# Three pieces of hand-written order moved in a transformer layer with routed experts

## The chip, the cores and the metric

The kernel runs on one core of a Trainium2 chip. The time is device time in microseconds (us) of one execution; the kernel before took 610.46 us (median of 3 runs, 609.15 to 611.83).

## The reference, cut to what matters

The input is x, 4 x 512 token numbers. What is computed (float32, cut):

```python
h = emb[x] + positions                                   # B=4 batches, T=512 rows, C=256
h = h + attn(layernorm(h))                               # 16 heads, latent size 32, causal softmax
h = h + moe(layernorm(h))

def moe(x):                                              # 16 experts, 4 chosen per row
    tidx, tw = route(x)                                  # scores, 2 of 4 groups, then 4 experts
    hid = silu(x @ gate[e].T) * (x @ up[e].T)            # for each expert e, inner size 128
    routed = sum over chosen e of tw * (hid @ down[e].T)
    shared = silu(x @ sh_gate.T) * (x @ sh_up.T) @ sh_down.T    # 2 shared experts, every row
    return routed + shared
```

## The kernel before, in words

**Order.** Each engine runs one stream of instructions. All streams are cut from one list of named pieces, which `attention_pieces` (L103) and `moe_pieces` (L188) write; each engine walks the list and does its own part of every piece (`STAGES`, L1606), with semaphores between the engines. So the place of a piece in the list sets the order on every engine and on every DMA queue: SP's queue carries loads and stores (its pieces are kload, qload, maxT, zero, xnorm of the tail, xload, down and store), POOL's carries indirect DMAs beside POOL's arithmetic, ACT's carries the loads of expert weights.

**Attention.** There are 16 groups g, four heads each, four groups to a batch b; phase is g % 4. The loop at L124 lays out, for group g, the main pieces: 11 max tiles of the next group (PE multiplies q and k into one of two banks, L697, L700; DVE reduces the bank to row maxima, L983) and 10 score tiles of this group (PE L719, L723; exp on ACT, L837), with values pieces (PE L738). After the last max tile PE transposes the row maxima (maxT, L706), DVE copies them (L991) and SP's DMA puts them into the q stack; the next group's scores wait for that. Beside the main pieces `spread_over` (L93) puts extras at a fraction of the group: projections with rotary tables (rope: PE L667, DVE L964; rope_sum and rope_parts on POOL, L572 and L579), latq (PE L679), vproj and cproj (PE L757), transposes of normed rows (xT), routing (route, 8 parts on DVE, L1040 to L1110), and the norm of a later batch:

- stats: DVE bn_stats and bn_aggr (L923, L929), then rstd on POOL (L550, L552)
- xnorm: four DVE instructions over SBUF rows (L945), kind norm1 into xn, kind tail into xrow
- bias: four POOL additions (L567), which wait for xnorm; embed: one POOL addition of positions for a batch (L527)

The norm for batch b + 2 stands in phase 3 of batch b, xnorm at 0.70 of the group. Its reader is xT in phase 0 of batch b + 1, at 0.25. Batch 1's own norm stands at 0.68 of the first stretch of max tiles and is not touched.

**Experts.** Rows are scattered to DRAM by expert (scatter, POOL L1376), in two chunks of two batches. A routed unit ("R", c, q) loads two tiles of 128 such rows (xload, SP L1396); a shared unit ("S", t) loads one tile t of 128 rows (SP L1390) and runs both shared experts on it. There are 48 routed and 16 shared units, in the order of `UNITS` (L47), where the shared ones are last: units 48 to 63. Unit n goes through xcols (transposes PE L1405; xb_hi ACT L1417; xb_lo DVE L1425), gate_up (12 matmuls, L1475; silu ACT L1484; product DVE L1489), hidden (transposes PE L1495; hidr_hi ACT L1502; hidr_lo DVE L1509) and down (6 matmuls, L1534). A routed unit's result is copied on ACT (L1546) and stored by SP (L1556); a shared unit's is added to the rows by DVE (L1567). Every fourth routed unit reads a table of expert offsets on PE first (L1432).

At the turn n of the loop in `moe_pieces` stand gate_up n, hidden n - 1, xcols n + 2, xload n + 5 and down n - 2. After gate_up and after down one entry of `chain` is taken: it brings batch 3 from the last attention group through projection, norm, routing and placement (place, DVE, small instructions over SBUF), so two entries a turn. gate_up 0 waits for the first xb_lo and, where it is a routed unit, for all 16 routed weights.

**Weights.** A set k is loaded on ACT's queue (stage, L1194), copied as its high part on ACT (weights, L1198), and the low part is a difference on DVE or POOL (L1202; POOL has k = 2, 5, 8, 11, 13, 15, 16, 17). Sets 16 and 17 lie where the last scores are, so they load only after these. Before, set k is expert k, and 16 and 17 are the shared experts; the stage pieces of 16 and 17 are in the chain's second entry, their weights pieces in the sixth and seventh.

**Sums.** When a place p (tiles 0 to 7, 8 to 11, 12 to 15) has its results in DRAM, gather t brings the four results of each row with four indirect DMAs on POOL's queue (L1583), into one of two buffers; gather t waits for combine t - 2. combine t is four DVE instructions that add them with their weights (L1597). A store follows when down and combine of the tile are both done.

```python
        for p, first, at in ((0, CH_UNITS + 2, CH_UNITS + 3), ...
            if n == first:
                pieces += [("gather", t) for t in range(tile, tile + tiles)]
            m, odd = divmod(n - at, 2)
            if 0 <= m < tiles and not odd:
                pieces.append(("combine", tile + m))
```

So gathers stand at n = 26, 42 and 50; the first combines at n = 27, 45 and 53, then every second turn.

Of the kernel before, what the change touches and what calls it, by code (L numbers as in the profile page):

```python
# [46 lines left out]
UNITS = [("R", c, q) for c in range(NCH) for q in range(CH_UNITS)] + [("S", t) for t in range(B * NT)]  # L47
# [55 lines left out]
def attention_pieces():  # L103
# [20 lines left out]
    for g in range(NG):  # L124
# [20 lines left out]
        if phase == 3 and b + 2 < B:  # L145
            extras += [(0.02, ("stats", "norm1", b + 2, 0)), (0.49, ("stats", "norm1", b + 2, 1)),
                       (0.70, ("xnorm", "norm1", b + 2)),
                       (0.80, ("bias", b + 2, 0)), (0.90, ("bias", b + 2, 1))]
            if b + 3 < B:
                extras.append((0.73, ("embed", b + 3)))  # L150
# [37 lines left out]
def moe_pieces():  # L188
# [3 lines left out]
    chain = [[("renorm", g)], [("stage", k) for k in range(NE, NX)] + [("pos", 1), ("place", 1, 0)],  # L192
             [("yT", b, 0), ("yT", b, 1)], [("place", 1, 1)],
             [("cproj", b, 0)], [("cproj", b, 1), ("weights", NE)],
             [("stats", "tail", b, 0), ("stats", "tail", b, 1), ("weights", NE + 1)], [("place", 1, 2)],
# [9 lines left out]
    pieces = [("xcols", 1), ("xload", 3), ("xload", 4)]  # L205
    added, summed, stored = set(), set(), 0
    for n in range(NU + 2):
# [17 lines left out]
        for p, first, at in ((0, CH_UNITS + 2, CH_UNITS + 3),  # L225
                             (1, FIRST_R[1] + FIRST_TILES // 2 + 2, FIRST_R[1] + FIRST_TILES // 2 + 5),
                             (2, LAST_R + 3, LAST_R + 6)):
            tile, tiles = PLACES[p]
            if n == first:
                pieces += [("gather", t) for t in range(tile, tile + tiles)]  # L230
# [3 lines that stand above are left out]
                summed.add(tile + m)  # L234
# [21 lines left out]
def build_program(nc, io):  # L256
# [4 lines left out]
    with ExitStack() as ctx:  # L261
# [864 lines left out]
        wex, wsh = wall[:, 0:NE, :], wall[:, NE:NX, :]  # L1126
# [60 lines left out]
        def act_stage(act, k):  # L1187
            if k == 0:
                wait_latents_done(act)
                wait_maxrow(act, NG - 2)  # L1190
            if k == EARLY_LOADS:
                wait_maxrow(act, NG - 1)
            wait_weights_room(act, k)
            nc.scalar.dma_start(weight_raw(k), io["experts"][k]).then_inc(w_in[k], 16)  # L1194
# [259 lines left out]
        def pe_gate_up(pe, n):  # L1454
# [3 lines left out]
            if n == FIRST_S:  # L1458
                wait_weights(pe, NX - 1)
# [3 lines left out]
            if kind == "R" and UNITS[n][2] == 0:  # L1463
                if UNITS[n][1] == 0:
                    wait_weights(pe, NE - 1)
# [280 lines left out]
```

## Time and profile before

| what | value |
|---|---|
| median of 3 runs | 610.46 us (609.15 to 611.83) |
| the profiled execution's own time | 612.14 us |
| its span, first to last instruction | 610.3 us |
| PE busy | 534.7 us, 88% |
| DVE busy | 428.3 us, 70% |
| ACT busy | 271.8 us, 45% |
| POOL busy | 260.2 us, 43% |
| mean granted TensorE clock | 0.908 |

Shares are of the span. Engines: PE is the matrix engine (PEld its weight loads), DVE the vector engine, ACT the scalar engine, POOL GpSimd, SP the engine that only issues DMAs; a q behind a name (SPq, ACTq) means a DMA issue. A granted clock of 1 is 2.4 GHz and of 0.5 is 1.2 GHz. The span and the execution's own time differ by what lies ahead of the first and behind the last instruction.

### The profile page before, as it was taken

The page shows a single profiled execution, that of the slowest core. Times are in us where ns is not written, and L with a number is a line of the kernel's source. Part 1 is how long each engine was busy: PE and PEld are TensorE (multiplying, and loading weights), DVE is VectorE, ACT ScalarE, POOL GpSimd, SP SyncE. Part 2 cuts the span into 40 slices and gives each one's busy share as a digit, 9 for nine tenths or more (in the row PEclk, how much of TensorE's full clock was granted, in tenths as well). Part 3 has the DMA queues.
Part 4 walks back from the last instruction along what each step waited for, and adds up shares of the span by engine and source line. Part 5 has one row for each costly group of instructions (what it writes and reads, how often), then busy time and mean ns, then how long its engine had stood idle before and what let it go on. Part 6 is the DMA issues. An engine that isn't in the chain of part 4 may idle for free.

```text
span 610.3 us, 11340 instructions
## 1 busy us (share of the span) xinstructions
PE 534.7 (88%) x3640; PEld 423.1 (69%) x3640; DVE 428.3 (70%) x949; ACT 271.8 (45%) x529; POOL 260.2 (43%) x250
## 2 busy tenths in 40 slices
PE   4867999979999779998997987588879987999997
PEld 3656665647767447775664664278879987999997
DVE  6676776685777776778868546958784436786795
ACT  2122345444453234453443335735646653666432
POOL 6825433370331250423306772505746036636660
PEclk9678799988998779999898857789999997999999
DMA  7359689789398568596894895425758666887772
GB/s 231 126 66 132 86 148 181 148 143 156 66 191 142 75 123 149 74 190 119 106 165 102 171 307 171 175 88 155 258 180 277 198 206 189 259 248 229 214 201 70
DMA packets 71895, 99.37 MB, mean 163 GB/s; under 512 B 8320, under 2 KB 51872, under 8 KB 71840
## 3 DMA queue, kind: packets, MB, share of 16 engines
q1 hardware_dynamic: 62336, 72.70, 56.5%
q0 software_dynamic: 6912, 18.88, 10.3%
q10 hardware_dynamic: 2592, 7.08, 3.4%
q8 instruction: 32, 0.52, 0.4%
q14 instruction: 23, 0.19, 0.1%
HBM read 35.58 MB, written 37.75 MB: 120 GB/s over the span
## 4 chain that ended last, share of the span: by engine, by line
PE 59%; DVE 20%; DMA 7%; issue 5%; POOL 4%; ACT 3%; SPq 1%; ACTq 0%; DVEq 0%; POOLq 0%
PE bank L1475 13%; PE bank L1534 6%; PE bank L667 6%; PE bank L697 5%; DVE rowmax L983 4%; PE bank L679 4%; PE bank L719 4%; PE bank L757 4%; PE bank L1405 4%; PE bank L738 4%; DVE prod L964 3%; POOL xg_dram L1376 2%; DMA qstack<-rowmaxT 2%; PE bank L1495 2%; PE bank L700 2%
## 5 line engine op out<-in xcount | busy, mean ns | idle before, releaser
L983 DVE TENSOR_REDUCE rowmax<-bank 128x1 f32<-128x512 f32 (+3 forms) x176 | 107.9, 635 | 54.0 <-PE bank L700 53.5
L837 ACT ACTIVATE probs<-bank 128x512 f32<-128x512 f32 x160 | 93.7, 599 | 90.5 <-PE bank L723 87.8
L572 POOL TENSOR_TENSOR prod<-prod 128x512 f32<-128x512 f32 x28 | 35.1, 1275 | 161.4 <-DVE prod L964 161.4
L1475 PE MATMUL bank<-wall,xb_hi 128*128 (+1 forms) x512 | 98.7, 291 | 5.3 <-DVE xb_lo L1425 4.4
L697 PE MATMUL bank<-kstack,qstack 96*128 96x512 f32 (+3 forms) x256 | 87.7, 403 | 4.8 <-DVE rowmax L983 3.6
L719 PE MATMUL bank<-qstack,kstack 97*128 97x512 f32 (+3 forms) x256 | 81.3, 387 | 6.7 <-DMA qstack<-rowmaxT 6.1
L1475 PEld LDWEIGHTS bank<-wall,xb_hi 128*128 128x128 f32 x512 | 82.0, 196 | 7.5 <-issue 7.2
L1376 POOL DMA_INDIRECT xg_dram<-xrow,slot x64 | 63.8, 997 | 46.1 <-DVE slot L1329 27.6
L1475 PE MATMUL bank<-wall,xb_lo 128*128 (+1 forms) x256 | 73.6, 288 | 0.0
L697 PEld LDWEIGHTS bank<-kstack,qstack 96*128 96x128 f32 x256 | 47.8, 213 | 24.8 <-DVE rowmax L983 15.4
L1484 ACT ACTIVATE hs<-bank 128x256 f32<-128x256 f32 x64 | 24.6, 384 | 72.2 <-PE bank L1475 72.1
L1534 PE MATMUL bank<-wall,hidr_hi 128*128 (+1 forms) x256 | 54.7, 307 | 0.3 <-issue 0.3
L1489 DVE TENSOR_TENSOR hs<-bank,hs 128x256 f32<-128x256 f32 x64 | 26.9, 420 | 40.0 <-ACT hs L1484 39.9
L719 PEld LDWEIGHTS bank<-qstack,kstack 97*128 97x128 f32 x256 | 47.6, 210 | 10.5 <-DMA qstack<-rowmaxT 7.4
L1583 POOL DMA_INDIRECT xn<-y_dram,slot x32 | 31.1, 972 | 48.0 <-issue 32.3
L1475 PEld LDWEIGHTS bank<-wall,xb_lo 128*128 128x128 f32 x256 | 50.3, 197 | 0.0
L738 PE MATMUL bank<-probs,val 128*32 128x256 f32 (+3 forms) x512 | 48.1, 475 | 2.3 <-ACT probs L837 2.3
L700 PE MATMUL bank<-masks 128*128 128x128 bf16 (+2 forms) x176 | 47.9, 272 | 0.0
L1425 DVE TENSOR_TENSOR xb_lo<-bank,xb_hi 128x512 fp32r<-128x512 f32 (+1 forms) x64 | 39.6, 619 | 10.7 <-ACT xb_hi L1417 10.5
L723 PE MATMUL bank<-masks 128*128 128x256 bf16 (+1 forms) x160 | 44.5, 278 | 0.0
L1534 PEld LDWEIGHTS bank<-wall,hidr_hi 128*128 128x128 f32 x256 | 40.1, 195 | 0.6 <-issue 0.4
L1405 PE MATMUL bank<-ident,xg 128*128 128x128 f32 x224 | 37.0, 284 | 2.4 <-DVE h_all L1018 1.2
(216 smaller groups left out, 1154.8 us busy)
## 6 DMA issues: line engine op xcount, KB each, us to landing
xg_dram<-zrow SPq DMA_DIRECT2D x48, 256.0 KB, 9.0
xg<-xg_dram SPq DMA_DIRECT2D x48, 256.0 KB, 2.9
y_dram<-ysb SPq DMA_DIRECT2D x48, 256.0 KB
qstack<-qlat_hi SPq DMA_DIRECT2D x32, 256.0 KB, 7.7
kstack<-krope_hi SPq DMA_DIRECT2D x64, 128.0 KB, 5.1
wraw<-in_experts ACTq DMA_DIRECT2D x18, 384.0 KB, 6.1
qstack<-qlat_lo SPq DMA_DIRECT2D x16, 256.0 KB, 9.3
kstack<-krope_lo SPq DMA_DIRECT2D x32, 128.0 KB, 4.7
```

The costliest lines, as they stand in the source:

```text
L697: nc.tensor.matmul(bank[:, col:col + width], qstack[g % NSTACK][0:96, h0 + h, i * P:(i + 1) * P], kstack[g % NSTACK][0:96, h0 + h, 0:width ...
L700: nc.tensor.matmul(diagonal, ident_b, mask_qk.unsqueeze(1).broadcast_to([P, heads, P]), start=False, stop=True).then_inc(mx_mm, 1)
L719: nc.tensor.matmul(bank[:, col:col + T - P * j], kstack[g % NSTACK][:, h, j * P:(j + 1) * P], qstack[g % NSTACK][:, h, j * P:T], start=(co ...
L723: nc.tensor.matmul(diagonal, ident_b, mask_kq.unsqueeze(1).broadcast_to([P, len(blocks), P]), start=False, stop=True).then_inc(st_mm, 1)
L738: mm = nc.tensor.matmul(pv_bank[32 * h:32 * h + 32, j * P:T], val[:, j, g % NGB * GH + h, :], probs[:, (g * ST_UNITS + u) % P_SLOTS, col:c ...
L837: nc.scalar.activation(probs[:, k % P_SLOTS, :], st_banks[k % 3][:], ACT.Exp, scale=SCORE_SCALE).then_inc(st_exp, 1)
L983: nc.vector.tensor_reduce(rowmax[:, h0:h0 + heads, i], mx_banks[k % 2][:, 0:heads * width].rearrange("p (h w) -> p h w", h=heads), AX_X, A ...
L1376: nc.gpsimd.indirect_dma_start(out=xg_dram[c], out_offset=bass.IndirectOffsetOnAxis(ap=slot[:, j:j + 1], axis=0), in_=xrow[b % 2][:, t % N ...
L1405: mm = nc.tensor.transpose(bank[:, cut:cut + P], xg[n % 3][:, k, c * P:(c + 1) * P], ident[:])
L1425: nc.vector.tensor_tensor(out, bank[:, 0:width], hi.bitcast(F32), ALU.subtract).then_inc(xb_lo, 1)
L1475: mm = nc.tensor.matmul(bank[:, k * GU:(k + 1) * GU], lhs, moving(n, k, first, offsets), start=(j == 0), stop=(j == len(terms) - 1))
L1534: mm = nc.tensor.matmul(out, lhs, moving(n, k, first, offsets_of[n]), start=(j == 0 and not (shared and k)), stop=(j == 2 and not (shared ...
```

## The change

The norm of batch b + 1 now stands in phase 0 of batch b (for b = 1 and 2): xnorm right after the group's first max tile, embed at 0.40, bias at 0.62 and 0.72. Its stats stay one group earlier, the second half at 0.40 instead of 0.49. The weight sets are loaded with the shared experts as k = 0 and 1 and the routed ones as k = 2 to 17; the stage pieces of 16 and 17 stand first in the expert part, their weights pieces in the chain's fifth and sixth entries. Four shared units run as units 0 to 3, the 48 routed ones as 4 to 51, the twelve other shared ones as 52 to 63; the first shared unit waits for k = 0 and 1 alone, the first routed one for all 18. Gathers stand at n = 30, 46 and 54, two turns behind the last unit that they need, as before; the first combines stand at n = 34, 50 and 58.

```diff
--- before.py
+++ after.py
@@ -44,7 +44,9 @@
 SLOT_TILES = CH_PAIRS // P + NE
 CH_UNITS = SLOT_TILES // 2
 NTHR = CH_TILES
-UNITS = [("R", c, q) for c in range(NCH) for q in range(CH_UNITS)] + [("S", t) for t in range(B * NT)]
+AHEAD = 4
+UNITS = ([("S", t) for t in range(AHEAD)] + [("R", c, q) for c in range(NCH) for q in range(CH_UNITS)]
+         + [("S", t) for t in range(AHEAD, B * NT)])
 PLACES = ((0, 2 * NT), (2 * NT, NT), (3 * NT, NT))
 FIRST_TILES = NT * TOPK + NE
 NU = len(UNITS)
@@ -143,11 +145,12 @@
         if phase == 0 and b + 1 < B:
             extras += [(0.25, ("xT", b + 1, 0)), (0.33, ("xT", b + 1, 1))]
         if phase == 3 and b + 2 < B:
-            extras += [(0.02, ("stats", "norm1", b + 2, 0)), (0.49, ("stats", "norm1", b + 2, 1)),
-                       (0.70, ("xnorm", "norm1", b + 2)),
-                       (0.80, ("bias", b + 2, 0)), (0.90, ("bias", b + 2, 1))]
-            if b + 3 < B:
-                extras.append((0.73, ("embed", b + 3)))
+            extras += [(0.02, ("stats", "norm1", b + 2, 0)), (0.40, ("stats", "norm1", b + 2, 1))]
+        if phase == 0 and 1 <= b < B - 1:
+            extras.append((0.01, ("xnorm", "norm1", b + 1)))
+            if b + 2 < B:
+                extras.append((0.40, ("embed", b + 2)))
+            extras += [(0.62, ("bias", b + 1, 0)), (0.72, ("bias", b + 1, 1))]
         if b >= 1:
             extras += [[(0.77, ("yT", b - 1, 0)), (0.95, ("yT", b - 1, 1))],
                        [(0.30, ("cproj", b - 1, 0)), (0.50, ("cproj", b - 1, 1)), (0.56, ("stats", "tail", b - 1, 0)),
@@ -189,10 +192,10 @@
 
 
     g, b = NG - 1, B - 1
-    chain = [[("renorm", g)], [("stage", k) for k in range(NE, NX)] + [("pos", 1), ("place", 1, 0)],
+    chain = [[("renorm", g)], [("pos", 1), ("place", 1, 0)],
              [("yT", b, 0), ("yT", b, 1)], [("place", 1, 1)],
-             [("cproj", b, 0)], [("cproj", b, 1), ("weights", NE)],
-             [("stats", "tail", b, 0), ("stats", "tail", b, 1), ("weights", NE + 1)], [("place", 1, 2)],
+             [("cproj", b, 0), ("weights", NE)], [("cproj", b, 1), ("weights", NE + 1)],
+             [("stats", "tail", b, 0), ("stats", "tail", b, 1)], [("place", 1, 2)],
              [("xnorm", "tail", b)], [("place", 1, 3)] + [("scatter", 1, m) for m in range(NT)],
              [("x2T", b, 0), ("x2T", b, 1)], [("place", 1, 4)],
              [("router", b)], [],
@@ -202,7 +205,7 @@
              [("pos", 2), ("place", 2, 0)],
              [("place", 2, 1)], [("place", 2, 2)],
              [("place", 2, 3)] + [("scatter", 2, m) for m in range(NT)], [("place", 2, 4)]]
-    pieces = [("xcols", 1), ("xload", 3), ("xload", 4)]
+    pieces = [("stage", k) for k in range(NE, NX)] + [("xcols", 1), ("xload", 3), ("xload", 4)]
     added, summed, stored = set(), set(), 0
     for n in range(NU + 2):
         early = n - 1 == LAST_R
@@ -222,9 +225,9 @@
             if UNITS[done][0] == "S":
                 added.add(UNITS[done][1])
         pieces += chain.pop(0) if chain else []
-        for p, first, at in ((0, CH_UNITS + 2, CH_UNITS + 3),
-                             (1, FIRST_R[1] + FIRST_TILES // 2 + 2, FIRST_R[1] + FIRST_TILES // 2 + 5),
-                             (2, LAST_R + 3, LAST_R + 6)):
+        for p, first, at in ((0, FIRST_R[1] + 2, FIRST_R[1] + 6),
+                             (1, FIRST_R[1] + FIRST_TILES // 2 + 2, FIRST_R[1] + FIRST_TILES // 2 + 6),
+                             (2, LAST_R + 3, LAST_R + 7)):
             tile, tiles = PLACES[p]
             if n == first:
                 pieces += [("gather", t) for t in range(tile, tile + tiles)]
@@ -1123,7 +1126,7 @@
         wraw = sb(raw_scope, "wraw", [P, NX, EXP_COLS])
         raw_scope.close()
         wall = sb(moe, "wall", [P, NX, EXP_COLS], F32R)
-        wex, wsh = wall[:, 0:NE, :], wall[:, NE:NX, :]
+        wsh, wex = wall[:, 0:NSH, :], wall[:, NSH:NX, :]
         xb = [pair(moe, f"xb{i}", [P, 2, NC, P]) for i in range(2)]
         hs = [sb(moe, f"hs{i}", [P, 2, I]) for i in range(2)]
         hidr = [pair(moe, f"hidr{i}", [P, 2, P]) for i in range(2)]
@@ -1191,7 +1194,7 @@
             if k == EARLY_LOADS:
                 wait_maxrow(act, NG - 1)
             wait_weights_room(act, k)
-            nc.scalar.dma_start(weight_raw(k), io["experts"][k]).then_inc(w_in[k], 16)
+            nc.scalar.dma_start(weight_raw(k), io["experts"][(k - NSH) % NX]).then_inc(w_in[k], 16)
 
         def act_weights(act, k):
             act.wait_ge(w_in[k], 16)
@@ -1456,13 +1459,13 @@
             pe.wait_ge(xb_hi, n + 1)
             pe.wait_ge(xb_lo, n + 1)
             if n == FIRST_S:
-                wait_weights(pe, NX - 1)
+                wait_weights(pe, NSH - 1)
             if n == 0:
                 pe.wait_ge(mx_red, NMX * NG)
                 pe.wait_ge(st_exp, ST_UNITS * NG)
             if kind == "R" and UNITS[n][2] == 0:
                 if UNITS[n][1] == 0:
-                    wait_weights(pe, NE - 1)
+                    wait_weights(pe, NX - 1)
                 pe.wait_ge(place_done, (1, len(PLACES))[UNITS[n][1]])
             if n >= 4:
                 pe.wait_ge(hid_ready, n - 3)
```

## Rows read from the trace of the kernel before

**Rows 1.** By stretch: us, five engines' busy (x count), clock, DMA share, GB/s

```profile
135.20:156.20 21.00, 20.40 (x122) 14.57 (x122) 11.60 (x20) 8.19 (x14) 2.71 (x4) 0.87 0.72 126
224.00:245.00 21.00, 20.41 (x122) 14.56 (x122) 12.09 (x23) 8.19 (x14) 1.18 (x1) 0.87 0.73 126
```

**Rows 2.** PE's waits: total us, times, longest

```profile
PE bank L706 <- DVE rowmax L983: 18.3, 8, 4.2
```

**Rows 3.** Timeline of DVE, last of PE, around batch 0's last group: start, us

```profile
62.55 1.37 DVE L945 TENSOR_SCALAR xn<-h_all,meanvar,rstd 128x256 f32<-128x256 f32 x4
...
128.66 5.22 DVE L945 TENSOR_SCALAR xn<-h_all,meanvar,rstd 128x256 f32<-128x256 f32 x4 [0.53 <-POOL rstd L552]
...
140.56 1.29 DVE L983 TENSOR_REDUCE rowmax<-bank 128x1 f32<-128x512 f32 x2 [4.65 <-PE bank L700]
...
135.22 0.37 PE L706 MATMUL bank<-ident,rowmax 128*16 128x128 f32 x1 [3.97 <-DVE rowmax L983]
```

**Rows 4.** Timeline of POOL, DVE and PE, end of batch 1's last group

```profile
217.05 2.57 POOL L579 TENSOR_TENSOR krope_lo<-prod,krope_hi 128x512 fp32r<-128x512 f32 x2
...
217.26 3.15 DVE L945 TENSOR_SCALAR xn<-h_all,meanvar,rstd 128x256 f32<-128x256 f32 x4
...
224.00 0.37 PE L706 MATMUL bank<-ident,rowmax 128*16 128x128 f32 x1 [4.20 <-DVE rowmax L983]
```

**Rows 5.** Chain of waits behind batch 0's stop: start, us, what

```profile
137.03 2.86 PE bank L757 x12
...
143.16 1.49 PE bank L757 x12
```

**Rows 6.** Start of the experts: DVE, PE, POOL timelines; one DMA issue row

```profile
394.61 1.27 DVE L1425 TENSOR_TENSOR xb_lo<-bank,xb_hi 128x512 fp32r<-128x512 f32 x2
...
396.32 0.79 PE L1475 MATMUL bank<-wall,xb_hi 128*128 x2 [4.37 <-DVE xb_lo L1425]
...
416.06 0.40 PE L1475 MATMUL bank<-wall,xb_hi 128*128 x2
...
418.76 1.84 POOL L1202 TENSOR_TENSOR wall<-wraw,wall 128x768 fp32r<-128x768 f32 x1
...
419.05 2.68 DVE L945 TENSOR_SCALAR xrow<-h_all,meanvar,rstd 128x256 f32<-128x256 f32 x4
...
wraw<-in_experts ACTq DMA_DIRECT2D x18, 384.0 KB, 6.1
```

**Rows 7.** Timelines of PE, POOL and DVE around the first gathered sum

```profile
484.54 0.38 PE L1495 MATMUL bank<-ident,hs 128*128 128x128 f32 x2
...
495.96 0.38 PE L1495 MATMUL bank<-ident,hs 128*128 128x128 f32 x2
...
507.04 0.66 PE L1495 MATMUL bank<-ident,hs 128*128 128x128 f32 x2 [5.09 <-DVE hidr_lo L1509]
...
515.43 0.38 PE L1495 MATMUL bank<-ident,hs 128*128 128x128 f32 x2
...
499.46 0.95 POOL L1583 DMA_INDIRECT xn<-y_dram,slot  x1 [0.30 <-issue]
...
506.55 0.94 POOL L1583 DMA_INDIRECT xn<-y_dram,slot  x1 [1.01 <-DVE h_all L1597]
...
504.23 2.04 DVE L1597 SCALAR_TENSOR_TENSOR h_all<-xn,w,h_all 128x256 f32<-128x256 f32 x4 [5.95 <-DMA xn<-y_dram,slot]
```

**Rows 8.** The end: POOL's and DVE's timelines, then the chain of waits

```profile
592.33 0.94 POOL L1583 DMA_INDIRECT yg<-y_dram,slot  x1 [0.30 <-issue]
...
595.72 2.04 DVE L1597 SCALAR_TENSOR_TENSOR h_all<-yg,w,h_all 128x256 f32<-128x256 f32 x4
...
598.67 0.41 DVE L1567 TENSOR_TENSOR h_all<-bank,h_all 128x256 f32<-128x256 f32 x1
...
607.69 0.42 DVE L1567 TENSOR_TENSOR h_all<-bank,h_all 128x256 f32<-128x256 f32 x1 [0.79 <-PE bank L1534]
...
597.64 1.44 PE bank L1475 x12
```

## The prediction

> **What bounds the kernel now.** I read the profile in four steps. First the view by stretch: TensorE (PE) works for nearly all of two stretches, yet its mean granted clock there is 0.87 [rows 1]. A lower clock under a busy PE means that something stopped it just before, so I looked for its stops. Second the list of waits: PE stood 18.3 us in eight places before the transpose of the row maxima (L706), each time for the last reductions of VectorE (DVE) [rows 2]. Third the timelines around the two longest of these, in the last group of batch 0 and of batch 1: both follow an xnorm for the batch after next [rows 3, 4]. Fourth the timelines where the expert part starts, where the first gathered rows are summed, and at the end [rows 6 to 8]. PE sets the time everywhere, and the change adds and removes no matmul: it can only move PE's stops.
>
> **Part 1, norm rows.** Before, the four xnorm instructions stand between the reductions of max tiles 8 and 9, so tiles 9 and 10 and the transpose wait for them. Alone, four take 1.37 us; in batch 0's last group they take 5.22 us, in batch 1's 3.15 us [rows 3, 4]. Both times POOL runs krope_lo beside them, SBUF to SBUF (2.57 us in batch 1 [rows 4]), and in batch 0 embed after it.
>
> Batch 0: PE stops for 3.97 us [rows 3]. Without xnorm the last reduction ends 5.22 us earlier, before PE asks, so all 3.97 us go. The stop also costs clock: 0.87 over 21.00 us is 2 x 0.13 x 21.00 = 5.5 us at 1.2 GHz [rows 1]. Twelve vproj matmuls take 2.86 us there and 1.49 us a little later at 2.4 GHz, 0.52 of it [rows 5], so 5.5 x 0.48 = 2.6 us come back. Together 6.6 us.
>
> Where xnorm lands: right after the first reduction of the next group. DVE had been idle for 4.65 us ahead of that reduction, and a pair of reductions takes 1.29 us [rows 3]. The second one now comes 1.4 us later, but PE has latq's six matmuls and vproj's twelve (1.49 us) to do before it needs that bank [rows 5]. POOL's embed still starts when krope_lo ends, since nothing precedes it in POOL's queue, and is over by then; bias is moved further back. I cost the new place at nothing; with that cover gone it is 1.4 us, twice.
>
> Batch 1: PE stops for 4.20 us [rows 4]. Here route's part 6 (four SBUF to SBUF instructions) stands behind xnorm and slides up into the same POOL work. xnorm lost 3.15 - 1.37 = 1.8 us to it; I let route lose as much, so the stop shrinks to 1.8 us, a gain of 2.4 us, and half of the 2.6 us of clock: 3.7 us. Bounds: 2.4 us (the clock falls all the same) and 6.8 us (no stop). The stats, moved from 0.49 to 0.40, and POOL's bias and embed have no waiter near: nothing.
>
> **Part 2, shared experts first.** PE stops 4.37 us until 396.32, and the releaser is not a weight but DVE's xb_lo pair, which starts at 394.61, behind the last weight differences [rows 6]. DVE's order stays the same, so shared weights that are there early free nothing. But a shared unit has half the columns and gate_up 0 needs only the first of the pair: half of 1.27 us, halved again, with the fixed cost about 0.4 us, so 395.0. It also reads no table of expert offsets ahead of its matmuls. PE can start at 395.1: 1.2 us gained. The transposes, down matmuls and y copies of four routed units change places with those of shared ones. Four additions of 0.41 us [rows 8] move to where DVE is busy, and four xb_lo there become some 0.3 us shorter: nothing.
>
> The new wait: routed unit 4 needs all weights, and two load last. Their DMAs are issued before xcols 1, so before 394.61, and land 6.1 us later [rows 6], by 400.7. Their ACT copies stand in the two halves of n = 2, two turns of some 2.9 us ahead of unit 4, so I put them at about 409 and 412. POOL's differences of 1.84 us follow, the second no longer behind rstd: done by about 414, where it used to end at 420.60. Unit 4 started at 416.06 [rows 6], now some 1.5 us earlier. I cost this at nothing; the far bound is both POOL instructions in its way, 3.7 us. Behind it PE holds hidden 3 and down 2. SP's queue loses four 256 KB stores here and has them back later; POOL's scatters keep their place behind these differences.
>
> The first difference now runs beside place(1, 1), whose operands lie in SBUF. The trace shows such a meeting: four xrow instructions beside the second difference took 2.68 us instead of 1.37 [rows 3, 6]. That meeting goes (1.3 us) and a new one comes; I net them to nothing.
> The Trainium skill (SBUF - State Buffer, section SBUF: two separate sides) says that whichever of VectorE and GpSimd starts first holds their shared port pair for its whole instruction; by it each difference could block place for its full 1.84 us, and Part 2 would be 1.2 - 3.7 + 1.3 = -1.2 us, a loss.
>
> **Part 3, sums later.** DVE reaches the first sum and stands 5.95 us for gathered rows; hidden 26 is queued behind, and PE stops for 5.09 us [rows 7]. The transposes of hidden (L1495) come once a unit. From 484.54 to 495.96 four units take 11.42 us; the four from there to 515.43 take 19.47. The stop with its clock is worth 8.0 us [rows 7]. Now DVE arrives three units, 8.6 us, later against a wait of 5.95: no stop, and 2.6 us to spare.
>
> The price is at the end. The last sums stand at n = 58, 60, 62, 64 instead of 53 to 59, the last one between down 62 and down 63 (607.69) [rows 8]. Gather 15 is released by sum 13, now behind down 58: 598.67 + 0.4 + 2.04 = 601.1. From release to first issue is 0.3 us (the first sum ended at 506.27, POOL went on at 506.55), and the four issues are 0.95 + 0.30 = 1.25 us apart, so the last is at 605.1. Its rows land no more than 595.72 - 592.33 = 3.4 us later in this part, and 4.77 us in the routed part [rows 7, 8]: 608.5 to 609.9. Then a sum of 2.04 us, and down 63 at 610.6 instead of 607.69: 2.9 us lost, up to 4.3. The sum at 62 pushes the last hidden by under 1 us, inside this.
>
> **Sum.** 6.6 + 3.7 + 1.2 + 8.0 - 2.9 = 16.6 us. The profiled execution took 612.14 us around a span of 610.3; it would take 595.5, its span 593.7. It stood 1.7 us above the median of 610.46, from which I count: 593.9 us.
>
> **Rivals.**
> (a) *The meeting of DVE and POOL decides the start of the experts.* Both differences block place, and hidden and cproj behind it. For it: 2.68 us instead of 1.37 [rows 6]. Against: place's instructions are short, and several fit between. Part 2 is -1.2 instead of +1.2, and if the clock falls once more another 2.6 us are lost: 598.9 us. The port rule quoted above is this rival's.
> (b) *The stops move.* Max tile 3 waits for the delayed second reduction, and in batch 1 the stop keeps the clock down. Part 1 is then 3.97 + 2.4 - 2 x 1.4 = 3.6 us: 600.6 us. Against: 2.9 us of other matmuls lie between.
> (c) *All stops and all clock go:* 6.8 us in batch 1, and the last rows are there when wanted, which leaves 1.9 us of the 2.9: 589.8 us.
> (d) *The sums don't do what they say.* The first gather starts no earlier than before; if its rows come 2.6 us later than in [rows 7], DVE stands again and up to 8.0 us are given back: 601.9 us.
> (e) *Slower: the gathers become a chain that sets the end.* Each tile's gather waits for the sum two tiles before. A link is 0.3 + 3.75 + 3.4 to 4.77 + 2.04, so 9.5 to 10.9 us; the sums are 11.4 us apart (routed units) or 10.4 (shared: in the chain, gate_up's matmuls start eleven times from 571.59 to 597.64, 2.6 us apart, the last as in [rows 8]). Between the first gather at n = 30 and the end lie 35 units, some 95 us, and eight links. Over 11.8 us a link the chain decides and each further microsecond costs 8; at 14.3 us, rows landing 3.4 us later than the worst seen, the time is 614 us. Nothing in the trace lands so late.
>
> **How the numbers follow.** My forecast, its parts within 2 us of the sum, has 0.45; (a) 0.18, (b) 0.14, (c) 0.14, (d) 0.04, (e) 0.02, and 0.03 for a change too small to see. The bounds of the parts (Part 1 down by 1.3 or up by 3.1, Part 2 by 2.4, the tail by 1.4) with (a) to (c) give 588 to 602.5. About 0.5% (3.1 us) is what a measurement can tell from no change here: faster 0.94, within it 0.04, slower 0.02.
>
> **What would show it.** Right: L706's waits fall from 18.3 us to about 12; the two stretches have a clock near 1; xnorm takes 1.4 us for its four; DVE does not stand before the first sum, but about 1 us before the last. Wrong: PE stops of over 1 us at max tiles 1 to 3 of groups 4 and 8, at unit 4, or at hidden 1 to 3; or DVE standing before each sum.

## The result, and the profile after

The changed kernel took 589.87 us (median of 4 runs, 586.84 to 592.47) against 610.11 us beside it (median of 4, one run more than in the 610.46 above): ratio 0.9677, 95% interval 0.9636 to 0.9718. Ratios and intervals, here and below, leave out runs over 1.5% above the fastest of the same kernel, and medians do not; among those left out are one of e5's (696.8 us, at a granted clock of 0.64), five of e2's six and six of e3's twelve, the profiled ones of e2 and e3 too. The forecast was 593.9 us, range 588.0 to 602.5. The profiled execution took 592.47 us around a span of 590.7 us; that of before, 612.14 around 610.3. I split the 19.6 us between the two spans at points that every kernel has: the copies of rowmaxT (one a group) and the first and last hidden transposes of the experts.

| stretch | before | after | difference | forecast |
|---|---|---|---|---|
| start to rowmaxT of group 3 | 117.00 | 118.62 | +1.6 | 0 |
| group 3 to 5 (norm, batch 0) | 43.56 | 37.99 | -5.6 | -6.6 |
| group 7 to 9 (norm, batch 1) | 46.20 | 40.63 | -5.6 | -3.7 |
| group 10 to 11 | 24.94 | 22.18 | -2.8 | 0 |
| the other groups | 142.71 | 142.04 | -0.7 | 0 |
| rowmaxT 15 to hidden 63 | 230.66 | 219.40 | -11.3 | -9.2 |
| behind hidden 63 | 5.23 | 9.79 | +4.6 | +2.9 |

Both stretches behind a batch's last group, by windows (length; PE, PEld, DVE, ACT, POOL busy; clock; DMA share; GB/s), answer to [rows 1]:

```profile
133.60:154.60 21.00, 20.42 (x145) 15.15 (x142) 13.68 (x26) 9.98 (x18) 4.41 (x5) 1.00 0.83 169
217.00:238.00 21.00, 20.41 (x144) 15.29 (x143) 14.26 (x29) 10.05 (x18) 3.77 (x4) 1.00 0.77 127
```

In both stretches PE is as busy as it was, and executes 145 matmuls where it did 122, at a granted clock of 1.00 instead of 0.87. The list of waits shows what stopped and what did not [rows 2]:

```profile
PE bank L709 <- DVE rowmax L986: 9.7, 7, 2.1
...
PE bank L700 <- DVE rowmax L986: 5.4, 6, 1.5
```

The transpose's waits went from 18.3 to 9.7 us, where I had forecast about 12; another 2.4 us of the fall are in groups 7 and 11, whose stops were 3.35 us each and are 2.1. The second row is new work for the reader: the max tiles' own waits were 3.6 us in 4 places before and are 5.4 in 6. The timelines of PE and DVE name the two new ones (start, duration, engine, line; idle before and its releaser):

```profile
127.22 0.74 DVE L926 BATCH_NORM_STATS2 stats<-h_all 128x6 f32<-128x256 f32 x2
127.88 0.36 DVE L932 BATCH_NORM_AGGREGATE meanvar<-stats 128x2 f32<-128x6 f32 x4
128.16 0.99 DVE L986 TENSOR_REDUCE rowmax<-bank 128x1 f32<-128x384 f32 x2
...
128.74 0.50 PE L700 MATMUL bank<-kstack,qstack 96*128 96x256 f32 x2 [0.88 <-DVE rowmax L986]
...
211.50 0.50 PE L700 MATMUL bank<-kstack,qstack 96*128 96x256 f32 x2 [0.87 <-DVE rowmax L986]
...
216.89 0.27 PE L709 MATMUL bank<-ident,rowmax 128*16 128x128 f32 x1 [0.34 <-DVE rowmax L986]
...
137.43 1.38 DVE L948 TENSOR_SCALAR xn<-h_all,meanvar,rstd 128x256 f32<-128x256 f32 x4
...
220.58 1.37 DVE L948 TENSOR_SCALAR xn<-h_all,meanvar,rstd 128x256 f32<-128x256 f32 x4
```

The second half of the stats, moved from 0.49 to 0.40, stands ahead of a pair of reductions for which PE waits: 0.88 us in each batch. xnorm at its new place takes 1.38 us and nobody waits for it. In batch 1 the stop at the transpose is 0.34 us, where I had left 1.8.

At the start of the experts, timelines of DVE, PE and POOL [rows 6]:

```profile
381.68 0.74 DVE L1428 TENSOR_TENSOR xb_lo<-bank,xb_hi 128x256 fp32r<-128x256 f32 x2
...
382.19 0.77 PE L1478 MATMUL bank<-wall,xb_hi 128*128 128x256 f32 x2 [4.25 <-issue]
...
394.38 1.86 POOL L1205 TENSOR_TENSOR wall<-wraw,wall 128x768 fp32r<-128x768 f32 x1 [14.45 <-ACT wall L1201]
397.70 1.84 POOL L1205 TENSOR_TENSOR wall<-wraw,wall 128x768 fp32r<-128x768 f32 x1 [1.45 <-ACT wall L1201]
...
404.30 1.37 DVE L948 TENSOR_SCALAR xrow<-h_all,meanvar,rstd 128x256 f32<-128x256 f32 x4
```

PE starts 20.73 us behind the last rowmaxT (361.46) instead of 21.90 (374.42 to 396.32): 1.2 us, as forecast. DVE's xb_lo pair starts as far behind the last rowmaxT as before (20.2 us), but PE follows 0.5 us after its start instead of 1.7. The last weight difference ends at 399.54; routed unit 4 starts at 400.98, and the matmuls themselves don't stop. There is less room than that looks: PE's sequencer, which runs ahead of the matmuls, left its wait for the weights at 399.58 and then read the table of expert offsets until 400.67, so the 1.4 us were all but used. xrow's four take 1.37 us instead of 2.68. The first sum, from DVE's and PE's timelines [rows 7]:

```profile
481.66 0.38 PE L1498 MATMUL bank<-ident,hs 128*128 128x128 f32 x2
...
493.07 0.38 PE L1498 MATMUL bank<-ident,hs 128*128 128x128 f32 x2
...
498.67 0.38 PE L1498 MATMUL bank<-ident,hs 128*128 128x128 f32 x2
...
501.47 0.38 PE L1498 MATMUL bank<-ident,hs 128*128 128x128 f32 x2
...
500.90 1.52 DVE L1600 SCALAR_TENSOR_TENSOR h_all<-xn,w,h_all 128x256 f32<-128x256 f32 x3
```

The first two rows are hidden 27 and 31: 11.4 us apart instead of 19.5. The next two are hidden 33 and 34, around the sum at 500.90: it waits for nothing, and PE passes it in its usual 2.8 us. Last the end: the chain of waits (start, duration, what), then POOL's and SP's last rows [rows 8]:

```profile
580.11 2.89 DMA yg<-y_dram,slot
...
583.05 0.04 issue
583.09 0.50 DVE h_all L1600
...
585.23 0.43 DVE h_all L1570
```

```profile
578.86 0.95 POOL L1586 DMA_INDIRECT yg<-y_dram,slot  x1 [0.30 <-issue]
580.11 1.10 POOL L1586 DMA_INDIRECT yg<-y_dram,slot  x1 [0.30 <-issue]
...
576.95 9.11 SPq L1607 DMA_DIRECT2D out<-h_all  x5
```

DVE is done at 585.66 and the stores at 587.6 (Sync's last record), but the span is 590.7. What is left is an instruction that counts as no work: POOL's final DRAIN, behind its last gather. From the records of the traces:

```
kernel   last gather issued   POOL DRAIN   stores done   span
before   592.33               to 602.49    610.1         610.3
after    580.11               to 590.43    587.6         590.7
```

### The profile page after: what moved, and what is told of

The parts are those of the page before. It is cut to its first block, busy times and chain, and to the rows that moved or that the text cites. A ratio compares the mean times of both kernels' runs of the same rounds, so it can differ in the third digit from the quotient of the medians.

```text
span 590.7 us, 11336 instructions
## 1 busy us (share of the span) xinstructions
PE 525.3 (89%) x3640; PEld 416.3 (70%) x3640; DVE 419.7 (71%) x949; ACT 272.6 (46%) x529; POOL 259.5 (44%) x250
## 4 chain that ended last, share of the span: by engine, by line
PE 62%; DVE 21%; issue 5%; DMA 4%; ACT 3%; POOL 3%; ACTq 0%; SPq 0%; POOLq 0%; DVEq 0%
PE bank L1478 12%; PE bank L670 7%; PE bank L700 6%; PE bank L1537 5%; DVE rowmax L986 5%; PE bank L722 5%; PE bank L760 4%; PE bank L741 4%; PE bank L682 4%; PE bank L1408 3%; DVE prod L967 3%; DMA qstack<-rowmaxT 2%; PE bank L703 2%; PE bank L1498 2%; PE bank L726 2%
## 5 line engine op out<-in xcount | busy, mean ns | idle before, releaser
L1478 PE MATMUL bank<-wall,xb_hi 128*128 (+1 forms) x512 | 97.3, 288 | 5.0 <-issue 4.9
L700 PE MATMUL bank<-kstack,qstack 96*128 96x512 f32 (+3 forms) x256 | 86.0, 396 | 6.7 <-DVE rowmax L986 5.4
L1478 PEld LDWEIGHTS bank<-wall,xb_hi 128*128 128x128 f32 x512 | 80.5, 193 | 6.6 <-issue 6.3
L1487 ACT ACTIVATE hs<-bank 128x256 f32<-128x256 f32 x64 | 24.6, 384 | 68.3 <-PE bank L1478 68.3
L1537 PE MATMUL bank<-wall,hidr_hi 128*128 (+1 forms) x256 | 53.5, 301 | 0.3 <-issue 0.3
L741 PE MATMUL bank<-probs,val 128*32 128x256 f32 (+3 forms) x512 | 46.8, 462 | 2.4 <-ACT probs L840 2.4
L1420 ACT CAST xb_hi<-bank 128x512 fp32r<-128x512 f32 (+1 forms) x64 | 34.3, 536 | 7.3 <-PE bank L1408 4.7
```

The costliest lines, as they stand in the source:

```text
L700: nc.tensor.matmul(bank[:, col:col + width], qstack[g % NSTACK][0:96, h0 + h, i * P:(i + 1) * P], kstack[g % NSTACK][0:96, h0 + h, 0:width ...
L741: mm = nc.tensor.matmul(pv_bank[32 * h:32 * h + 32, j * P:T], val[:, j, g % NGB * GH + h, :], probs[:, (g * ST_UNITS + u) % P_SLOTS, col:c ...
L1478: mm = nc.tensor.matmul(bank[:, k * GU:(k + 1) * GU], lhs, moving(n, k, first, offsets), start=(j == 0), stop=(j == len(terms) - 1))
L1537: mm = nc.tensor.matmul(out, lhs, moving(n, k, first, offsets_of[n]), start=(j == 0 and not (shared and k)), stop=(j == 2 and not (shared ...
```

## The experiments

Norm means the change in the attention part (xnorm, embed, bias and stats), sums the moved combines, shared first all the rest. "Behind last rowmaxT" runs to hidden 63, "behind hidden 63" to the end of the span, both of the profiled run.

| kernel | median us (runs) | before beside it | ratio (interval) | behind last rowmaxT | behind hidden 63 |
|---|---|---|---|---|---|
| e1 norm | 594.61 (6) | 609.15 | 0.9766 (0.9719 to 0.9814) | 230.1 | 5.2 |
| e2 sums | 600.63 (6) | 609.15 | none | 221.9 | 5.2 |
| e3 shared first | 608.20 (12) | 609.15 | 0.9938 (0.9887 to 0.9988) | 226.6 | 7.8 |
| e4 later places' sums early | 592.03 (6) | 609.15 | 0.9748 (0.9696 to 0.9800) | 222.8 | 7.8 |
| e5 norm and sums | 586.96 (6) | 607.46 | 0.9665 (0.9615 to 0.9715) | 222.7 | 5.2 |
| e6 e5, weights early | 590.02 (6) | 607.46 | 0.9724 (0.9683 to 0.9765) | 223.0 | 5.2 |
| e7 one late gather | 614.68 (4) | 607.46 | 1.0126 (1.0077 to 1.0175) | 233.1 | 11.1 |
| e8 POOL's pieces late | 604.48 (12) | 607.46 | 0.9948 (0.9915 to 0.9982) | 229.7 | 5.2 |
| f1 the change again | 591.62 (6) | 606.95 | 0.9767 (0.9720 to 0.9813) | 220.1 | 9.8 |
| f2 e5 again | 588.20 (6) | 606.95 | 0.9691 (0.9650 to 0.9732) | 221.6 | 5.2 |
| f3 three shared ahead | 595.31 (6) | 606.95 | 0.9825 (0.9781 to 0.9868) | 225.6 | 7.8 |
| f4 route alone | 590.06 (6) | 606.95 | 0.9722 (0.9681 to 0.9764) | 223.1 | 5.2 |

e2's runs (588.27 to 602.03) were too uneven for a ratio. The runs of one kernel spread by more than most terms here (the changed kernel's ten: 586.84 to 596.06, 1.6%; e3's twelve: 598.95 to 612.17, 2.2%), so I read terms from stretches of the traces and use the medians for the whole.

### The three parts alone (e1, e2, e3)

```diff
 e1, on before
-  (0.70, ("xnorm", "norm1", b + 2)),
+  extras.append((0.01, ("xnorm", "norm1", b + 1)))
   ...   (stats, embed and bias as in the change)
 e2, on before
-  (0, CH_UNITS + 2, CH_UNITS + 3)
+  (0, CH_UNITS + 2, CH_UNITS + 6)
   ...   (the other two places as in the change)
 e3, on after: both taken back
```

> The kernel before with the norm rows alone moved. Theory A (stops and clock both come back): in the two changed traces the distances between the copies of row maxima from group 3 to 5 and from 7 to 9 fell by 5.6 and 5.6 us, so this kernel gains 11.2 us, 1.8%, about 599 us. Rival B (only the idle time comes back, the clock finds another time to fall): 3.97 + 4.20 less the 1.1 us of waiting that is left, 7 us, about 603 us. Rival C (my prediction, with route losing 1.8 us to POOL): 10.3 us.

> The kernel before with the first sums alone moved later (n = 30, 46, 54). Theory A: the stop before the first sum with its clock is worth 8.0 us, and the end loses time to the last instruction of POOL, a drain that ended 10.2 to 10.3 us after the issue of the last gather in both traces. The last gather would be issued about 3 to 5 us later than before relative to the last unit, the drain ends just about with or up to 3 us behind the last store, so the gain is 5 to 8 us (602 to 605 us). Rival B (my prediction): the end loses 2.9 us because DVE waits for the rows of the last gather, gain 5.1 us, and the drain ends before the last store.

> The kernel before with the shared experts' weights first and four shared units first, the sums at their old distances from the gathers. Theory A: a start of the experts 1.2 us earlier behind the last max group and another 1 to 1.5 us from the scatter of smaller units, about 2 us gained, 608 us; the stop before the first sum stays at about 5 us. Rival B: the meeting of POOL's weight differences with place costs what is gained, 610 us or more. Rival C: the last sums now stand nearer to the end, so POOL's drain (10.2 us behind the last gather) sets the end and costs 1 to 3 us: 610 to 612 us.

Norm rows alone took off 14.5 us at the median, more than the prediction's 10.3 and theory A's 11.2, and DVE's old wait at the first sum stayed:

```profile
488.56 2.05 DVE L1598 SCALAR_TENSOR_TENSOR h_all<-xn,w,h_all 128x256 f32<-128x256 f32 x4 [5.58 <-DMA xn<-y_dram,slot]
```

Over profiles, groups 3 to 5 took 43.4 us (mean of four kernels with the norm at its old place and POOL's order untouched) and 38.0 (eight with it moved: 37.97 to 37.99); groups 7 to 9 took 45.2 and 40.0; groups 10 to 11 took 24.6 and 22.5. So the first two gains repeat in every kernel. The third, 2.1 us, had no step in the prediction, and e8, with xnorm at its old place, has it too (22.1). Sums alone took 8.1 us out of the body (hidden 0 to 63: 191.9 instead of 200.0) and cost nothing at the end; e5 and f2 against e1, which differ by the sums alone, say 7.5 and 9.0. Shared first alone took 3.0 us out of the body and 1.1 ahead of it, 1.4 of them at hidden 12 to 13, where a half-speed stretch was missing. With the sums moved as well the body gained 1.9 (190.2 against e5's 192.1). Alone it lost 2.6 behind hidden 63. By its ratio it is worth 0.6%, the interval reaching almost to nothing; by the medians, 0.2%.

### What sets the end (e4, e7)

```diff
 e4, on after
-  FIRST_TILES // 2 + 6), (2, LAST_R + 3, LAST_R + 7)
+  FIRST_TILES // 2 + 5), (2, LAST_R + 3, LAST_R + 6)
 e7, on before: POOL's last piece, ahead of the last stores
+  pool.wait_ge(y_mm, NU - 2)   ...
+  indirect_dma_start(out=yg[0][:, 0, :], in_=y_dram..., slot[:, 63:64])
```

> The changed kernel with the sums of the second place one turn earlier (49, 51, 53, 55) and those of the last place one turn earlier (57, 59, 61, 63), the first place's as in the change. Theory A (the end is POOL's drain, 10.3 us behind the last gather, and gathers 12 to 15 are issued without a pause from the sum that frees the buffer of gather 12): the last gather is issued up to 2.6 us earlier, the span ends 2 to 3 us earlier, and the wait of DVE before the last sum goes: 587 us against 589.9. Rival B (a drain is as long as it is and the clock in the experts decides): no difference.

> The kernel before with one indirect DMA more on POOL, into a buffer that is free, when unit 61 has been multiplied (about 605.3 in the span), read by nobody. Theory A (the program ends no earlier than 10.2 to 10.3 us after the issue of the last indirect DMA): the span grows from 610.3 to 615.5, 5 us more. Rival B (the drain waits for the landing only, some 3 us, and the 10 us are chance): the span stays within 1 us.

e7's extra rows go where nobody reads them. POOL's timeline:

```profile
587.10 1.09 POOL L1584 DMA_INDIRECT yg<-y_dram,slot  x1 [0.30 <-issue]
601.15 0.94 POOL L1610 DMA_INDIRECT xn<-y_dram,slot  x1 [12.97 <-PE bank L1535]
```

The stores were done at 605.5, DVE at 603.5, and the span went on to 611.6: the DRAIN ended at 611.40, 10.25 us behind the extra issue. In the thirteen other profiles, whatever the kernel, that distance is 10.16 to 10.33 us. The expected 5 us show behind hidden 63, 11.1 us instead of 5.2, and not in the span, which is 1.3 us longer: this run was 4.6 us ahead of before's at hidden 63 (600.5 against 605.1), so the issue came at 601.15 and not at 605.3. So the mechanism is shown for this program: **POOL's DRAIN ends 10.2 to 10.3 us after the last indirect DMA is issued, and the program does not end before it.** e4 confirms it in the changed kernel: with the last gather 2.0 us nearer to its old place, the end came 2.0 us sooner behind hidden 63 (7.8 instead of 9.8). It gained nothing in all, since the earlier sums of the middle place met a new wait of DVE, and PE stood 2.6 us at hidden 50 behind it:

```profile
541.30 2.05 DVE L1600 SCALAR_TENSOR_TENSOR h_all<-xn,w,h_all 128x256 f32<-128x256 f32 x4 [2.60 <-DMA xn<-y_dram,slot]
```

### Shared first or last (e5, f1, f2, f3)

```diff
 e5 and f2, on before: norm and sums as in the change, units and weights untouched
 f3, on after
-AHEAD = 4
+AHEAD = 3
```

> Norm rows and sums moved as in the change, the shared experts left as before (loaded last, units 48 to 63). From the traces: between hidden 0 and hidden 63 shared-first gained 1.7 us against the sums alone (190.2 against 191.9), but behind hidden 63 the change needs 9.8 us and the sums alone 5.2, because POOL's drain ends 10.3 us after the last gather. Theory A: this kernel ends 5.2 us after hidden 63 and is 2.9 us faster than the change, about 587 us. Rival B: the clock decides more than either, and it is not to be told from the change (590 us). Rival C (the reasons of the change are right, shared-first is worth 1 us or more): 591 to 593 us.

> The changed kernel once more, as the measure of the three others on the same chip. All theories: about 590 us, ratio 0.967. Theory T (the end is set by POOL's final drain, 10.2 to 10.3 us after the last gather is issued): the last instruction lies 9.8 us behind the last hidden. With the four shared units back at the end (the kernel of norm rows and sums) it lies 5.2 us behind it: then this kernel is 4.6 us slower at the end and up to 2.4 us faster at the start of the experts, in all 2 us slower than that one.

> Norm rows and sums moved, shared experts last as before. Theory T: 587 to 588 us, 2 us under the changed kernel of the same call. Rival (shared first is worth its 1.2 us at the start and costs nothing at the end, and the single difference seen between the calls is spread): 1 to 2 us over the changed kernel.

> The changed kernel with three shared units ahead instead of four. Theory T: the last gather is issued 2.6 us earlier against the last hidden, so the last instruction lies 7.1 us behind the last hidden instead of 9.8, 2.6 us saved. Theory W (the weights have little room): in the changed kernel the last weight difference ended at 399.54 and routed unit 4 began at 400.98; unit 3 began at 398.19, so a routed unit 3 waits about 1.3 us for it. In all 1.3 us under the changed kernel. If unit 3 does not wait, 2.6 us under. Rival (the last sums and their store set the end, not the drain): still 9 us or more behind the last hidden.

Without shared first the last gather was issued 10.4 us ahead of hidden 63, with it 0.8: the four units moved ahead are missing behind the last routed unit. The chain of e5 ends as before's did, at DVE's last addition:

```profile
580.58 0.86 PE bank L1535 x6
...
582.79 0.42 DVE h_all L1568
```

From the last rowmaxT to the end of the span f2 and e5 need 226.9 and 227.9 us, f1 and the change 229.9 and 229.2. e5 has a half-speed stretch at hidden 12 to 13 that the three others lack; against f2, shared first gains 1.5 to 2.2 us ahead of hidden 63 and loses 4.6 behind it, so it costs 2.4 to 3.1 us; against e5 it costs 1.3 to 2.0. Measured beside each other, f2 was 3.4 us faster at the median, but the two ratios' intervals overlap, and the first measurements (0.9677 for the change, 0.9665 for e5) are no different. So the order of the two is likely, not proven. f3 confirmed the tail's step in size (7.8 us, forecast 7.1) but lost more at the start. Three of its timelines there, POOL, DVE and PE:

```profile
393.61 1.80 POOL L1205 TENSOR_TENSOR wall<-wraw,wall 128x768 fp32r<-128x768 f32 x1 [14.72 <-ACT wall L1201]
...
393.65 1.79 DVE L1300 TENSOR_TENSOR kept<-yg,kept 128x16 f32<-128x16 f32 x1
...
396.87 0.66 PE L1408 MATMUL bank<-ident,xg 128*128 128x128 f32 x4 [2.84 <-DVE h_all L1021]
...
402.02 0.50 PE L1478 MATMUL bank<-wall,xb_hi 128*128 x2 [2.36 <-issue]
```

An instruction of place on 16 columns, 0.17 us in the changed kernel (at 393.95, 0.4 us ahead of POOL's difference), started 0.04 us behind POOL's difference, took 1.79 us and ended with it; PE waited 2.84 us for what stood behind. This is my rival (a). Then PE stood 2.4 us before unit 3: 1.2 us until the last weight difference ended (399.01 + 1.81 = 400.82), itself late, and 1.2 us more in which PE's sequencer, let go only now, read the table of expert offsets. W's 1.3 us counted neither the meeting nor the table.

### POOL beside DVE (e6, e8, f4)

```diff
 e6, on e5
+  [("cproj", b, 0), ("weights", NE)], [("cproj", b, 1), ("weights", NE + 1)],
   ...   (the stage pieces first, as in the change)
 e8, on before: krope_lo of odd groups and embed
-  0.50, 0.64))[g % 2]   ...   (0.73, ("embed", b + 3))
+  0.80, 0.90))[g % 2]   ...   (0.97, ("embed", b + 3))
 f4, on e5: krope_lo alone, as in e8
```

> The kernel with norm rows and sums moved, shared experts still last, and only the load and the difference of weight sets 16 and 17 moved up as in the change. Theory A (what shared-first gained at hidden 4 and 13 came from the second POOL difference no longer meeting the xrow norm): the distance hidden 3 to 4 falls from 5.85 to 4.9 us and the time by about 1 us. Rival B (it came from the smaller units): 5.85 us stays.

> The kernel before, xnorm at its old place, but POOL's krope_lo and embed moved behind it (rope_parts of odd groups at 0.80 and 0.90, embed at 0.97). It tells the order from the meeting. Theory A (the meeting of DVE's xnorm with POOL's work makes the stop): xnorm takes 1.4 us instead of 5.2 and 3.2, the stops of 3.97 and 4.20 us shrink below 1 us, and most of the 11 us of the norm move is had without moving it, about 600 us. Rival B (the order makes it, 1.4 us of xnorm is already too much): stops of over 2 us stay, 606 us or more. Theory C: the stops shrink but krope_lo comes late and PE waits for the k stack two groups on: no gain.

> As the kernel of norm rows and sums, with POOL's krope_lo pieces of the odd groups at 0.80 and 0.90 instead of 0.50 and 0.64, so that route's part 6 in batch 1's last group meets none of them. Theory R (route's part 6 was slowed before by the bias additions as much as it is now by krope_lo, so its loss was already in the trace): its four instructions take 1.2 to 1.6 us instead of 2.3, and the wait of PE at the transpose behind them, 0.3 us, goes: at most 1 us in all. Rival (the clock in this stretch hangs on that wait): the two half-speed stretches of groups 6 to 8 go too and the kernel gains 3 us or more. If the later krope_lo is late for its reader, PE waits at its score tiles and the kernel is slower.

e6 shows the same meeting once more, DVE's row above POOL's:

```profile
390.92 1.80 DVE L1298 TENSOR_TENSOR kept<-yg,kept 128x16 f32<-128x16 f32 x1
...
390.89 1.80 POOL L1203 TENSOR_TENSOR wall<-wraw,wall 128x768 fp32r<-128x768 f32 x1 [15.06 <-ACT wall L1199]
```

It cost 1.6 us at hidden 2 (7.3 instead of 5.7), and the xrow meeting that went gave 1.3 back at hidden 4; in all e6 gained nothing (590.02 against e5's 586.96). These two rows and f3's are what the Trainium skill (SBUF - State Buffer, section SBUF: two separate sides) says of the shared port pair: the later one is blocked until the holder's instruction ends. In the changed kernel that instruction of place was done 0.3 us before POOL began, and the last one of its kind (0.28 us) began 0.1 us before POOL, in both of its profiles and in e3's and e4's.

In e8 xnorm kept its old place and met less of POOL's work:

```profile
130.11 2.24 DVE L945 TENSOR_SCALAR xn<-h_all,meanvar,rstd 128x256 f32<-128x256 f32 x4 [0.53 <-POOL rstd L552]
...
210.12 2.18 DVE L945 TENSOR_SCALAR xn<-h_all,meanvar,rstd 128x256 f32<-128x256 f32 x4
...
213.90 1.19 DVE L1101 TENSOR_TENSOR rt<-rt,chos 128x64 f32<-128x64 f32 x1
...
133.69 0.27 PE L706 MATMUL bank<-ident,rowmax 128*16 128x128 f32 x1 [0.99 <-DVE rowmax L983]
```

In batch 0, 3.0 of xnorm's 5.22 us and 3.0 of the 3.97 us stop went with POOL's pieces (2.24 us is still 0.9 over its time alone), and groups 3 to 5 took 38.1 us, as with the change. In batch 1 xnorm and route still met POOL's work, and the stop stayed at 3.76 us, half-speed stretch included, so there e8 does not part the meeting from the order. Two other groups became 1.8 us longer, and the kernel gained 0.5% (604.48, where theory A had about 600). Moving xnorm gets both batches; moving POOL's pieces gets one.

Why did route not lose 1.8 us in batch 1? Its part 6 in the kernel before, then after, then in f4 (DVE's timelines; the first fence also has what POOL ran):

```profile
220.49 2.76 POOL L567 TENSOR_TENSOR h_all<-h_all,consts 128x256 f32<-128x256 f32 x4 [0.88 <-DVE xn L945]
...
220.58 0.72 DVE L1096 SCALAR_TENSOR_TENSOR rt<-rt 128x64 f32<-128x64 f32 x1
221.33 0.65 DVE L1099 TENSOR_TENSOR chos<-rt 128x64 bf16<-128x64 f32 x1
222.01 0.65 DVE L1101 TENSOR_TENSOR rt<-rt,chos 128x64 f32<-128x64 f32 x1
```

```profile
213.13 0.65 DVE L1096 TENSOR_TENSOR rt<-rt 128x64 f32<-128x64 f32 x1
213.82 1.21 DVE L1099 SCALAR_TENSOR_TENSOR rt<-rt 128x64 f32<-128x64 f32 x1
215.06 0.23 DVE L1102 TENSOR_TENSOR chos<-rt 128x64 bf16<-128x64 f32 x1
```

```profile
209.01 0.22 DVE L1094 TENSOR_TENSOR rt<-rt 128x64 f32<-128x64 f32 x1
209.26 0.23 DVE L1097 SCALAR_TENSOR_TENSOR rt<-rt 128x64 f32<-128x64 f32 x1
209.52 0.23 DVE L1100 TENSOR_TENSOR chos<-rt 128x64 bf16<-128x64 f32 x1
209.78 1.24 DVE L1102 TENSOR_TENSOR rt<-rt,chos 128x64 f32<-128x64 f32 x1
```

Route was slowed before as well, by the bias additions: its four instructions (one is not shown in each of the first two fences, 0.2 us) took 2.2 us before and 2.3 after. It slid from one piece of POOL work into another and lost as much as it had before. f4 brings them only to 1.9 us, not to R's 1.2 to 1.6, since one still meets krope_lo. The 0.3 us stop went, and groups 7 to 9 took 38.9 us, but groups 5 to 6 and 9 to 10 became 1.8 us longer as in e8, and the kernel gained nothing (590.06 against 588.20).

## Why the prediction was right, and where it was not

**Part 1, batch 0 (forecast 6.6, measured 5.6).** The stop of 3.97 us and the 2.6 us of clock went as forecast. The missed term is "The stats ... have no waiter near: nothing": they made PE wait 0.88 us. 3.97 + 2.6 - 0.88 = 5.7.

**Part 1, batch 1 (3.7, measured 5.6).** The failed step is "I let route lose as much". Route lost no more than it had before, so the stop fell to 0.34 us and all the clock came back: 4.20 - 0.34 + 2.6 - 0.87 = 5.6. The two misses nearly cancel over both batches (10.3 forecast, 11.2 measured).

**Part 2 (1.2).** The start came 1.2 us sooner, for the reasons given. That unit 4 would not wait came true, but more narrowly than reckoned: its difference ended 1.4 us ahead, and PE's sequencer needed nearly all of it to read the table. "That meeting goes (1.3 us) and a new one comes; I net them to nothing" held only halfway: the old one went (hidden 3 to 4 in 4.87 instead of 5.85 us), the new one did not come, by 0.1 us. e6 and f3 show it coming, and in f3 the time with it. So (a) was real, and since nothing in the prediction had worked out that tenth, that the change escaped it is luck. Hidden 12 to 13 took 3.2 us instead of 4.6, for want of a half-speed stretch. No step of Part 2 is about that place, and e5 and f2 are the same program, with the stretch and without it. But it was missing in all four profiles with four shared units ahead and in two of the ten others, so whether Part 2 has a hand in it stays open. Against f2, shared first was worth 1.5 to 2.2 us ahead of hidden 63, where I had 1.2.

**Part 3, first sum (8.0, measured 8.1).** Right in mechanism and size.

**Part 3, the end (2.9, measured 4.6 behind hidden 63, and 0.6 at the last hidden).** The term is mis-sized, since it followed DVE alone. My chain had the last gather issued at the time of hidden 63; it was issued 0.8 us ahead of it, back to back with the others rather than released by sum 13. Its rows came within 2.9 us and the last sum waited 0.43 us, not 1. That path ended only 1.7 us later behind hidden 63 than before. POOL's DRAIN, hidden by 7.6 us behind the stores before, then ended 2.8 us behind them. I also booked the whole loss to the sums: e2 and e3 show that the sums alone cost nothing at the end and shared first alone 2.6 us; the other 2.0 come with both.

**The total.** By stretches: -11.2 (norm) -8.1 (first sum) -3.2 (start and the rest of the body, 1.4 of it at hidden 12 to 13) +4.6 (end) = -17.9, against 16.6 forecast. The rest of the profiled 19.6 is group 10 to 11 (-2.8), the small stretches (-0.7) and a start 1.6 us later. Misses of both signs lie under that small difference, so part of the number's closeness is luck. The size of the whole is also known less well than its interval says: by the medians the change gained 20.2 us the first time and 15.3 as f1 (ratio 0.9767, 0.9720 to 0.9813), and the two intervals do not touch. The time lies at that of rival (c), but its end did not happen; (b), (d) and (e) did not either: no PE stop at max tiles 1 to 3 of the next groups, none at the first sum, no chain of gathers.

**Open.** Groups 10 to 11 became 2.8 us shorter in two steps, PE's rows before and after:

```profile
290.41 0.27 PE L706 MATMUL bank<-ident,rowmax 128*16 128x128 f32 x1 [3.35 <-DVE rowmax L983]
...
278.03 0.27 PE L709 MATMUL bank<-ident,rowmax 128*16 128x128 f32 x1 [2.14 <-DVE rowmax L986]
```

The stop is 1.2 us shorter, and a half-speed stretch of 3.4 us (from 273.9) is gone, worth 1.7 at most. The stop is 3.4 us in before, e6, f2 and f4 and 2.1 in the ten others, so it does not hang on the norm. The half-speed stretch lies there in all four profiles with xnorm and POOL's order as before and not in the changed one, though PE had not stood for over 0.2 us in the 20 us ahead of it in the kernel before; why, no run shows. So the prediction's sentence that a lower clock under a busy PE means a stop just before does not hold there. Open too is whether the change without shared first is truly faster.

## What to carry to other kernels

Before you let an instruction slide into work that may slow it, look whether the trace already shows it slowed by something else: its alone-time, not its shown time, is the base. A stop of the matrix engine for the vector engine can cost more than its own length, by the clock behind it (here 2.6 us beside 3.97), so ask for the clock of the stretch after every stop. And at a kernel's end follow every engine to its last record, not only the one whose work ends last: moving cover (here four units) from the end to the start uncovers whatever the end was hiding.

## What the runs showed of the hardware

POOL's DRAIN ended 10.16 to 10.33 us after the program's last indirect DMA was issued, in all fourteen profiles, also where the rows landed in 2.9 us; in six of them (the change, e3, e4, e7, f1, f3) that was later than the last store. A DVE instruction of 0.17 us over SBUF took 1.8 us when it started 0.03 to 0.04 us behind a POOL instruction of 1.8 us, twice, and ended with it. PE's sequencer takes 1.2 to 1.4 us from the end of its wait for the weights to the unit's first matmul where it has the table of expert offsets to read (f3 and the change); matmuls already under way hide that, and a stop lays it bare. And the same program ran at half clock at one place in one profile and at full in another: e5 had 3.4 us of it behind hidden 12, f2 none. In the nine profiles with the norm moved the half-speed time was 84 to 101 us in all. At most half of such a difference is time, and where PE stands none of it: the changed kernel's two profiles have 98 and 87 us, and their spans differ by 1.4 us.
